# A decoder layer with cross-attention: two first transfers issued by ScalarE, the context transferred ahead of the second half of the q/k weights

## The diff under test

SyncE no longer issues wself and the first half of wqk. ScalarE issues both, on its own queue, ahead of its first activation. On SyncE's queue the transposed context of sequence 0 now stands ahead of the second half of wqk. Nothing else changes: the same bytes go to the same tiles, with the same semaphores.

```diff
@@ block.sync
             sp.dma_start(X[:, :, :], x_in.rearrange("b s d -> s b d")).then_inc(x_in_s, 16)
-            sp.dma_start(wself[:, :, :], wself_in).then_inc(wself_in_s, 16)
             sp.dma_start(turns[:, :, :], turns_in).then_inc(turn_in_s, 16)
...
-            load_qk(0)
+            load_T(0)
             load_qk(1)
-            load_T(0)
             load_N(0)
             sp.dma_start(last[:, :], last_in).then_inc(last_in_s, 16)
             load_vo(0)
@@ block.scalar
+            act.dma_start(wself[:, :, :], wself_in).then_inc(wself_in_s, 16)
+            first = slice(0, H // 4)
+            act.dma_start(wqk[:, first, :], wqk_in[:, first, :]).then_inc(wqk_in_s[0], 16)
             self_exp(0)
             for j in range(FOLDS):
                 fold(j)
```

## The program it belongs to

```python
x = x + self_attention(layernorm(x), wq, wk, wv)     # rotary turn of q and k, causal softmax; x is 16 x 100 x 128
x = x + cross_attention(layernorm(x), ctx, Wq, Wk, Wv, Wo, bo)
x = x + ffn(layernorm(x), ternary_weight, bias, act_scale)

def cross_attention(x, context, Wq, Wk, Wv, Wo, bo):  # context is 16 x 1444 x 96, 16 heads of 64
    q, k, v = (x @ Wq), (context @ Wk), (context @ Wv)
    scores = einsum('bqhd,bkhd->bhqk', q, k) * 64 ** -0.5
    out = einsum('bhqk,bkhd->bqhd', softmax(scores), v)
    return out @ Wo + bo
```

## The kernel as it stood

| what | before |
|---|---|
| time, median of 3 runs (lowest to highest) | 164.68 us (164.62 to 164.71) |
| the profiled execution's own time | 164.72 us |
| its span, slowest core (all cores) | 162.9 us (162.2 to 162.9) |
| TensorE busy | 155.9 us, 96% of the span |
| VectorE, ScalarE, GpSimd busy | 115.2, 95.8, 47.1 us |
| TensorE's granted clock, all slices | nine tenths or more |
| DMA engines' busy share in the first seven of 40 slices, tenths | 4, 9, 9, 9, 7, 4, 0 |
| bytes per second in the same slices, GB/s | 97, 198, 228, 307, 169, 150, 18 |
| share of the last-ending chain: TensorE, DMA, ScalarE, VectorE | 81%, 7%, 4%, 3% |

### Its profile

One profiled execution on the slowest core, in us unless ns is written; L12 is line 12 of the kernel. 1 busy time (PEld: TensorE's weight loads), 2 busy tenths in 40 slices (PEclk: granted clock), 3 DMA queues, 4 the chain that ended last, 5 costly groups with the idle time before them and its releaser, 6 DMA issues.

```text
span 162.9 us, 2694 instructions; the slowest of 8 cores (162.2 to 162.9 us)
## 1 busy us (share of the span) xinstructions
PE 155.9 (96%) x954; PEld 138.8 (85%) x954; DVE 115.2 (71%) x218; ACT 95.8 (59%) x146; POOL 47.1 (29%) x71
## 2 busy tenths in 40 slices
PE   8979898989999999999999999999999999999994
PEld 5667677879999999999888888889999999999873
DVE  2555859859966788878876779777995575557463
ACT  3018848756888567656766676666642766875300
POOL 3802992245134499900000000003300094000020
PEclk9999999999999999999999999999999999999999
DMA  4999740000000000260000014032000000000000
GB/s 97 198 228 307 169 150 18 4 2 0 0 2 4 0 2 0 42 152 4 0 1 0 0 50 106 2 77 76 4 0 0 0 0 4 0 13 2 4 0 13
DMA packets 8221, 7.05 MB, mean 43 GB/s; under 512 B 3957, under 2 KB 7248, under 8 KB 8208
## 3 DMA queue, kind: packets, MB, share of 16 engines
q1 hardware_dynamic: 8208, 6.88, 17.8%
HBM read 5.35 MB, written 0.11 MB: 33 GB/s over the span
## 4 chain that ended last, share of the span: by engine, by line
PE 81%; DMA 7%; ACT 4%; DVE 3%; SPq 1%; issue 1%; POOLq 0%; POOL 0%
PE banks L1090 31%; PE banks L1127 29%; PE banks L955 9%; DMA cT_raw<-in_ctxT 7%; PE banks L943 3%; PE banks L1000 2%; PE banks L1027 2%; PE banks L988 2%; PE banks L924 1%; ACT pr_hi L649 1%; PE banks L1050 1%; ACT cT_hi L572 1%; ACT banks L651 1%; DVE acc L779 1%; ACT G L617 1%
## 5 line engine op out<-in xcount | busy, mean ns | idle before, releaser
L649 ACT ACTIVATE pr_hi<-banks 128x768 fp32r<-128x768 f32 (+2 forms) x50 | 40.6, 812 | 41.3 <-PE banks L1090 41.3
L725 DVE TENSOR_REDUCE maxes<-banks 128x1 f32<-128x482 f32 x69 | 44.5, 653 | 16.1 <-PE banks L955 15.6
L872 DVE TENSOR_TENSOR pr_lo<-banks,pr_hi 128x768 fp32r<-128x768 f32 (+3 forms) x43 | 38.5, 894 | 6.4 <-ACT banks L651 6.2
L651 ACT ACTIVATE banks<-banks 128x768 f32<-128x768 f32 (+2 forms) x44 | 35.5, 807 | 0.0
L1090 PE MATMUL banks<-q_lo,cT_hi 96*128 96x384 f32 (+1 forms) x96 | 26.8, 360 | 0.4 <-DVE pr_lo L872 0.4
L955 PE MATMUL banks<-cT_hi,q_hi 96*128 96x482 f32 x69 | 26.3, 384 | 0.4 <-ACT q_hi L621 0.4
L1127 PE MATMUL banks<-pr_hi,cN_hi 128*97 128x384 f32 (+1 forms) x96 | 26.7, 345 | 0.0
L1090 PE MATMUL banks<-q_hi,cT_hi 97*128 97x384 f32 (+1 forms) x96 | 25.6, 348 | 0.0
L1090 PE MATMUL banks<-q_hi,cT_lo 96*128 96x384 f32 (+1 forms) x96 | 25.3, 344 | 0.0
L1127 PE MATMUL banks<-pr_hi,cN_lo 128*96 128x384 f32 (+1 forms) x88 | 23.8, 344 | 0.0
L1127 PE MATMUL banks<-pr_lo,cN_hi 128*97 128x384 f32 (+1 forms) x88 | 23.8, 344 | 0.0
(11 more groups left out here) (129 smaller groups left out, 161.0 us busy)
## 6 DMA issues: line engine op xcount, KB each, us to landing
cT_raw<-in_ctxT SPq DMA_DIRECT2D x2, 568.5 KB, 12.9
cN_raw<-in_ctx SPq DMA_DIRECT2D x2, 528.0 KB
wqk<-in_wqk SPq DMA_DIRECT2D x2, 448.0 KB, 8.4
wvo<-in_wvo SPq DMA_DIRECT2D x2, 448.0 KB, 12.0
G_st<-G SPq DMA_DIRECT2D x2, 192.0 KB, 2.8
o_st<-o_sb SPq DMA_DIRECT2D x2, 150.0 KB, 2.5
r_st<-rrow SPq DMA_DIRECT2D x2, 150.0 KB, 3.6
q_hi<-negmax SPq DMA_DIRECT2D x18, 0.5 KB, 2.1
```

The lines of the kernel that those rows point to most:

```text
L649: nc.scalar.activation(pr_hi[:, s % RING, part, 0:width], pair[:, part, :], ACT.Exp, scale=float(DH) ** -0.5).then_inc(hi_done, 1)
L651: nc.scalar.activation(full[:, part, :], pair[:, part, :], ACT.Exp, scale=float(DH) ** -0.5).then_inc(exp_done, 1)
L725: nc.vector.tensor_reduce(maxes[n][:, t, p:p + 1], here[:, 0:PW], AX.X, ALU.max).then_inc(misc_free, 1)
L872: low = nc.vector.tensor_tensor(pr_lo[:, r, part, 0:width], full, pr_hi[:, r, part, 0:width].bitcast(F32), ALU.subtract)
```

## On the chip

The edit cost 1.0% of the run time.

| | before | after |
|---|---|---|
| time, median (lowest to highest) | 164.69 us (164.62 to 164.80) | 166.48 us (166.07 to 166.69) |
| ratio to before, 95% interval | | 1.0105 (1.0082 to 1.0128) |
| the profiled execution | 164.72 us, span 162.9 us (core 3) | 166.28 us, span 164.5 us (core 1) |

The account below looks back on a forecast made before the run. The prediction took a serial start, then TensorE, to bound the kernel. It summed 164.7 + 1.4 (second half of wqk late) - 0.3 (better filled engines) = 165.8 us, range 164.4 to 166.9 us.

Parts of the forecast that it names:

- What bounds the kernel there: Around the change: a serial start, later TensorE, 96% busy over the span; a shift of the start reaches the end almost whole.
- The context, earlier, saves 0.27 us at most: ScalarE's rounding of the context: it landed 0.27 us after ScalarE was ready; landing earlier saves no more, fold copies staying ahead.
- The second half of wqk at about 14.0 us, plus 1.4 us: Second pair of folds: the half lands behind the context, so q starts at 17.4 us, not 15.93: plus 1.4 us.
- X "some tenths later": First VectorE instruction: X shares the engines with wself from another queue and may come some tenths later; no number in the sum.
- 0.3 us off for better filled engines: Transfers at the start: two queues may fill the engines better, taken as about 0.3 us off the time.

## Looking back

### Why the prediction was right on the time, and wrong on the cause

The measured loss is 1.8 us. Its main cause is that X, the first input that any engine needs, came late. On the slowest core of each profile the first VectorE instruction got X at 4.04 us instead of 3.12, and on all cores it was 0.8 to 1.5 us late. Before, X was first on SyncE's queue, which carried all inputs; now wself (192 KB) starts beside it at 0.74 us from ScalarE's queue, and half of wqk (448 KB) at 1.16 us. With ScalarE's two issues alone, the order on SyncE as before, the kernel took 166.47 us, the whole loss. With X late by another way, behind wself on the one queue, it took 166.34 us. The lateness costs twice. The chain of self-attention shifts. And TensorE, whose 19 filler matmuls (matmuls that only keep it busy) end at 4.99 us at the latest, stands idle for 1 to 2 us and is slow behind that on four of the eight cores: 12 fillers took 2.27 to 2.64 us instead of 1.51. On cores 4 and 6 the speed fell behind the wait (granted clock 0.50 on core 4 from 7 to 10 us, the 1.2 GHz level); on cores 1 and 3 TensorE had not become fast yet when the wait began (19 fillers in 4.21 us, 222 ns each against 126), and it stayed slow. Three other cores that began the wait as slow were fast behind it; why is open. With 24 fillers at the start for 19 the kernel took 165.68 us: about 0.8 us of the loss was the slow stretch, and 1.1 us was left with X late and no slow stretch. Turns (the rotary factors), 7.0 us from issue to landing on core 5 instead of 2.8, adds 0.5 us there; its own part of the kernel's time was not isolated.

The Trainium skill ("DMA: Bandwidth & Descriptors", section "Queues, rings and completion order") says that each DMA engine takes turns between the queues that have work for it, packet by packet. The landings agree, though no run shows single packets: X came 0.8 to 1.5 us later with work on the second queue, and the wself transfer, 2.5 to 3.1 us long on one queue, took 5.9 to 7.3 us when it was issued 1.2 us later, beside the context.

Point by point:

- **What bounds the kernel there.** The prediction said that a serial start comes first and that a shift of it reaches the end almost whole. This held: q was 1.50 us later, the span 1.6 us longer.
- **The context, earlier, saves 0.27 us at most.** Its wait did vanish: it landed at 10.9 us, 5.2 us before its use. From the folds' start to the context's rounding the start regained 0.42 us (1.93 - 1.51), 0.27 of it that wait. A gain, far smaller than the loss.
- **The second half of wqk at about 14.0 us, plus 1.4 us: this step failed.** It landed at 11.8 us and the folds never waited for it. The forecast had taken over the landing of the last of the same six transfers from before, 14.5 us, which was the latest of the eight cores there (12.5 to 14.6 us). In the changed kernel the last of the six landed at 11.2 to 13.0 us. And the folds themselves had moved from 11.31 to 13.24 us, past it. The mechanism exists: with the order alone changed, the kernel took 165.24 us, 0.6 us more than before, and the slowest core of that profile waited 0.62 us for the half and then ran its folds slowly.
- **X "some tenths later": right in kind, and mis-sized.** It was given no number in the sum; it was the main term, 0.9 us on the slowest core, and with what follows from it nearly all of the 1.8 us.
- **0.3 us off for better filled engines.** The last of the first six transfers did land sooner than before, by 0.0 to 2.1 us on the eight cores, and it brought nothing, since nothing awaited those bytes. Nor was it the two queues as such: the new order on one queue gave 11.6 to 13.2 us, two queues in the old order 11.3 to 14.0 us.
- **The idle gap of TensorE.** The prediction left it out. The 19 fillers cover a wait of a fixed length; with X about 1 us later the end of it was open, and the slow stretch cost 0.8 us of the 1.8.

So the time fell into the forecast range (165.8 us, up to 166.9) by luck: the term of 1.4 us was not there, and the lateness of X, which had been given no number, cost 1.8 us in its place. A look at which wait stands first in the chain, and what the change puts beside that transfer, would have found it.

### What to carry to other kernels

X was there at 3.0 to 3.2 us as the first transfer of the only queue, and at 3.75 to 4.5 us with a second queue at work beside it. Being first on a queue protects a transfer only from what that queue holds. Before moving an issue to another engine, ask which transfers are awaited first, and what will then be in flight beside them: here turns was issued 0.43 us sooner and the context 1.4 us sooner, and the one transfer that everything awaits came 0.8 to 1.5 us later. Filler matmuls are fitted to a wait, so when the wait grows they must grow with it: five more brought back 0.8 us of the 1.8.

### What the runs showed of the hardware

- A transfer of short rows can be slowed so much by one of long rows on another queue that it lands no sooner, though it is much smaller. wself (192 KB, rows of 1,536 bytes by its shape) took 2.5 to 3.1 us on the one queue behind X, and, with ScalarE's issues held back by 1.2 us, 5.9 to 7.3 us beside the context (568.5 KB, rows of 6,064 bytes), which landed first: at 8.7 us against 9.2 us for wself on core 3, issued 0.27 us apart. With the half of wqk (448 KB) ahead of the context instead, wself landed 7.0 us after its issue on core 4, and that half, issued 0.3 us sooner, also took 7.0 us. This would fit two queues that advance by rows rather than by bytes; it is inferred from landings, not measured row by row, and no run changed the row length alone.
- Holding ScalarE's issues back by about 1.2 us, to keep them off X, made the kernel 2.5 us slower than issuing them at once (169.02 against 166.48 us).
- A stretch of TensorE can run slowly with a granted clock of 1.00 in its rows: in the changed kernel 12 filler matmuls took 2.47 us on core 1, against 1.51 us in the kernel before, and on core 3 of the kernel before the 19 at the start took 4.21 us (222 ns each against 126 ns), all at 1.00 in the rows. So durations of equal matmuls are to be compared as well. The Trainium skill ("TensorE: Matmul & The Clock Gate", Part 1) names the two levels, 1.2 GHz when idle and 2.4 GHz when busy; the trace shows both on core 4, 0.50 and 1.00 in the rows; on core 1 only the durations differ, by a factor of 1.6.
